# A float32 recommendation layer: the product of the squares by Strassen's scheme, with sums made by accumulating transfers

**Profile.** How to read it: one execution, slowest core, us unless ns; L and a number is a source line. 1 busy time by engine, 2 the same in 40 slices (tenths; PEclk the granted TensorE clock), 3 DMA queues, 4 the chain that set the end, 5 groups by cost and what they waited for, 6 DMA issues and landing times.

```text
span 294.4 us, 3222 instructions
## 1 busy us (share of the span) xinstructions
PE 289.0 (98%) x1267; PEld 235.3 (80%) x1267; DVE 166.3 (56%) x173; ACT 135.7 (46%) x166; POOL 0.2 (0%) x4
## 2 busy tenths in 40 slices
PE   7999999999999999999999999999999999999996
PEld 3788877688888888888888888888888888888885
DVE  3656369999876787986732332635432439322332
ACT  3337534435535623623646846848546424544000
POOL 0000000000000000000000000000000000000000
PEclk9999999999999999999999999999999999999999
DMA  6999998242424654439385452543510000000222
GB/s 204 375 372 372 366 308 261 100 135 79 145 77 142 192 175 131 133 109 340 133 311 188 144 179 107 156 167 107 178 38 1 0 1 2 0 0 0 86 94 107
DMA packets 31103, 44.26 MB, mean 150 GB/s; under 512 B 2288, under 2 KB 20976, under 8 KB 31088
## 3 DMA queue, kind: packets, MB, share of 16 engines
q1 hardware_dynamic: 30656, 43.53, 44.0%
q10 hardware_dynamic: 432, 0.52, 0.6%
HBM read 41.95 MB, written 2.10 MB: 150 GB/s over the span
## 4 chain that ended last, share of the span: by engine, by line
PE 80%; DMA 9%; DVE 6%; SPq 3%; issue 1%; ACT 1%; DVEq 0%; ACTq 0%
PE psum L260 65%; PE psum L359 15%; DMA w_raw<-linT 9%; DVE sta_lo L523 2%; SPq L211 2%; DVE sig L489 1%; DVE mov_lo L532 1%; ACT sta_hi L395 1%; DVE lin L544 0%; DVE s L544 0%; DVE tau L518 0%; SPq L199 0%; SPq L227 0%; DVE lin L624 0%; SPq L218 0%
## 5 line engine op out<-in xcount | busy, mean ns | idle before, releaser
L260 PE MATMUL psum<-mov_hi,sta_hi 128*128 128x512 f32 x352 | 136.0, 392 | 1.3 <-DVE s L544 0.5
L260 PE MATMUL psum<-mov_hi,sta_lo 128*128 128x512 f32 x352 | 135.0, 389 | 0.0
L260 PE MATMUL psum<-mov_lo,sta_hi 128*128 128x512 f32 x352 | 134.9, 389 | 0.0
L260 PEld LDWEIGHTS psum<-mov_hi,sta_hi 128*128 128x128 f32 x352 | 65.9, 188 | 18.7 <-issue 1.6
L260 PEld LDWEIGHTS psum<-mov_hi,sta_lo 128*128 128x128 f32 x352 | 66.0, 188 | 14.2 <-DVE sta_lo L553 0.4
L260 PEld LDWEIGHTS psum<-mov_lo,sta_hi 128*128 128x128 f32 x352 | 66.1, 188 | 13.4
L395 ACT CAST sta_hi<-w_raw 128x1024 fp32r<-128x1024 f32 x19 | 20.0, 1052 | 49.8 <-PE psum L260 35.3
L532 DVE TENSOR_TENSOR mov_lo<-x,mov_hi 128x1024 fp32r<-128x1024 f32 x35 | 42.7, 1220 | 0.0
L589 DVE TENSOR_TENSOR sta_lo<-sig,sta_hi 128x512 fp32r<-128x512 f32 x16 | 11.1, 693 | 54.0 <-ACT sta_hi L440 54.0
L523 DVE TENSOR_TENSOR sta_lo<-w_raw,sta_hi 128x1024 fp32r<-128x1024 f32 x19 | 23.2, 1223 | 20.6 <-ACT sta_hi L395 20.6
L435 ACT ACTIVATE mov_hi<-x 128x1024 fp32r<-128x1024 f32 x16 | 17.0, 1060 | 30.8 <-PE psum L260 30.8
(11 more groups left out here) (49 smaller groups left out, 192.5 us busy)
## 6 DMA issues: line engine op xcount, KB each, us to landing
x<-xT SPq DMA_DIRECT2D x31, 512.0 KB, 7.3
w_raw<-emb SPq DMA_DIRECT2D x35, 256.0 KB, 3.3
w_raw<-linT SPq DMA_DIRECT2D x35, 256.0 KB, 4.2
sig<-emb SPq DMA_DIRECT2D x16, 256.0 KB, 3.4
outT<-lin SPq DMA_DIRECT2D x7, 256.0 KB, 2.0
w_raw<-w1T SPq DMA_DIRECT2D x1, 1024.0 KB, 5.3
w_raw<-w2T SPq DMA_DIRECT2D x1, 1024.0 KB, 7.5
x<-xT SPq DMA_DIRECT2D x1, 256.0 KB, 3.3
```

The costliest lines, as they stand in the source:

```text
L260: return nc.tensor.matmul(psum[:, bank, :], sta[:, st, d * P:(d + 1) * P], mov[:, mt, :], start=start, stop=stop, skip_group_check=skip)
```

**Old kernel.**

| | us |
|---|---|
| median of 3 runs (lowest, highest) | 296.61 (296.48, 296.74) |
| the profiled execution | 296.16 |
| its span | 294.4 |
| TensorE busy | 289.0 (98%) |
| VectorE busy | 166.3 (56%) |
| ScalarE busy | 135.7 (46%) |

**Reference program.**

```python
# sae_features 1024x2048, emb 2048x512, linear_w 512x2048, mlp1_w and mlp2_w 512x512, all float32
sum_emb = sae_features @ emb
sum_sq = sae_features * sae_features @ (emb * emb)
interaction = 0.5 * (sum_emb * sum_emb - sum_sq)
h = relu(interaction @ mlp1_w.T + mlp1_b)
interaction_out = h @ mlp2_w.T + mlp2_b
linear_out = sae_features @ linear_w.T + linear_b
return linear_out + interaction_out
```

**Patch.** The product of the squares is made by the same scheme of seven products: Q_A to Q_G, four steps each, 28 steps of 12 matmuls (two banks of 128x512, k in two tiles), 336 matmuls for 384. The four blocks of x are squared once each in place (A12 and A11 are loaded again, A21 and A22 are still there), and their sums z1 to z4 are made by 16 transfers from SBUF to SBUF that add to their target, issued by GpSimd; a further pair makes t4, a sum of blocks of emb squared. VectorE makes the other sums of emb's blocks (t1 to t3). Bank sets of two alternate, and VectorE reads each product's two banks out when it is done. The splitting of u is placed between the steps (`U_ORDER`), and w1 and w2 are loaded once z4 is there. Eviction of P_G and the squaring of P_F's sum are moved into the second stage. In the first stage P_A and P_B change places, so that it begins with A12 B21 in place of A11 B11; the arena's layout is changed to suit.

The core of the diff, with its indentation cut:

```diff
-PA, PB, PC, PE_, PD, PF, PG = range(7)
+PB, PA, PC, PE_, PD, PF, PG = range(7)
...
 RING = 3
+QA, QB, QE, QC, QF, QD, QG = range(7)
+U_ORDER = (0, 1, 6, 7, 2, 3, 4, 5)
+Q_STEPS = 7 * STEPS
+Q_RING = 4
+Q_FRESH = (QA, QB, QC)
...
+q_mov_at = [RING_AT + 16, RING_AT + 24, RING_AT, RING_AT + 8]
+qm_hi = [at(f"qm_hi{r}", [P, 2, NB], q_mov_at[r], F32R) for r in range(Q_RING)]
+qm_lo = [at(f"qm_lo{r}", [P, 2, NB], q_mov_at[r] + 4, F32R) for r in range(Q_RING)]
+qs_hi = [at(f"qs_hi{r}", [P, 4, NH], RING_AT + 32 + 8 * r, F32R) for r in range(2)]
+qs_lo = [at(f"qs_lo{r}", [P, 4, NH], RING_AT + 36 + 8 * r, F32R) for r in range(2)]
+f22 = at("f22", [P, 8, NH], WRAW_AT)
+t1 = at("t1", [P, 8, NH], WRAW_AT + 8)
+f11 = at("f11", [P, 8, NH], WRAW_AT + 16)
+f21 = at("f21", [P, 8, NH], TAU_AT)
+f12 = at("f12", [P, 8, NH], TAU_AT + 8)
...
+u_hi = [at("u_hi0", [P, DT, NB], WRAW_AT + 16, F32R), at("u_hi1", [P, DT, NB], TAU_AT + 8, F32R)]
+u_lo = [at("u_lo0", [P, DT, NB], WRAW_AT + 8, F32R), at("u_lo1", [P, DT, NB], R21_AT, F32R)]
...
+def q_source(m):
+    i, j = divmod(m, STEPS)
+    return sig_part(j) if i == QC else x_part({QA: A11, QB: A12, QE: A11, QF: A21, QD: A12, QG: A22}[i], j)
+def f_source(p):
+    i, h = divmod(p, 2)
+    return {QA: f11, QB: f21, QE: f11, QC: t1, QF: f12, QD: f22, QG: f21}[i][:, 4 * h:4 * h + 4, :]
+def f_half(f, h):
+    return f[:, 4 * h:4 * h + 4, :]
...
+    def load_again(q, j, loaded):
+        sp.wait_ge(x_lo_ready, {A12: PD, A11: PF}[q] * STEPS + j)
+        kh, bh = X_HALVES[q]
+        k = kh * 8 + 2 * j
+        sp.dma_start(x_part(q, j), xT[k:k + 2, :, bh * NB:(bh + 1) * NB].rearrange("a p n -> p a n")
+                     ).then_inc(loaded[j], 16)
...
+        if 19 <= n < 19 + STEPS:
+            load_again(A12, n - 19, r12_loaded)
+        if 23 <= n < 23 + STEPS:
+            load_again(A11, n - 23, r11_loaded)
+        if n == 25:
+            sp.wait_ge(w_combined, w_combinings(PF * STEPS + STEPS - 1))
+            load_f(f11, 0)
+        if n == 26:
+            sp.wait_ge(w_combined, w_combinings(PG * STEPS + 1))
+            load_f(f21, 2)
+    sp.wait_ge(w_combined, w_combinings(PG * STEPS + 3))
+    load_f(f12, 1)
...
+    load_f(f22, 3)
+    sp.wait_ge(qx_lo_ready, (QE + 1) * STEPS)
+    for j in range(STEPS):
+        sp.wait_ge(z4_summed[j], 16)
+    sp.dma_start(w1_raw[:], w1T.rearrange("t p n -> p t n")).then_inc(w1_loaded, 16)
+    sp.dma_start(w2_raw[:], w2T.rearrange("t p n -> p t n")).then_inc(w2_loaded, 16)
...
+@block.gpsimd
+def _(gp):
+    def sum_z1(j):
+        gp.wait_ge(z1_begun, j + 1)
+        gp.wait_ge(r_squared[A22], j + 1)
+        gp.dma_start(sig_part(j), x_part(A22, j), accum_op=ALU.add).then_inc(z1_summed[j], 16)
+    def sum_z3(j):
+        gp.wait_ge(r_squared[A21], j + 1)
+        gp.wait_ge(r_squared[A11], j + 1)
+        gp.dma_start(x_part(A21, j), x_part(A11, j), accum_op=ALU.add).then_inc(z3_summed[j], 16)
+    def sum_z2(j):
+        gp.wait_ge(z1_summed[j], 16)
+        gp.wait_ge(z3_summed[j], 16)
+        gp.wait_ge(qx_lo_ready, j + 1)
+        gp.dma_start(x_part(A11, j), sig_part(j), accum_op=ALU.add).then_inc(z2_summed[j], 16)
+    def sum_z4(j):
+        gp.wait_ge(z2_summed[j], 16)
+        gp.wait_ge(qx_lo_ready, STEPS + j + 1)
+        gp.dma_start(x_part(A12, j), x_part(A11, j), accum_op=ALU.add).then_inc(z4_summed[j], 16)
+    def sum_t4(h):
+        gp.wait_ge(t2_ready, h + 1)
+        gp.wait_ge(qw_lo_ready, 2 * QB + h + 1)
+        gp.dma_start(f_half(f21, h), f_half(f11, h), accum_op=ALU.add).then_inc(t4_summed[h], 16)
+    for j in range(3):
+        sum_z3(j)
+    sum_z1(0)
+    sum_z1(1)
+    sum_z3(3)
+    sum_z2(0)
+    sum_z1(2)
+    sum_z2(1)
+    sum_z1(3)
+    sum_z2(2)
+    sum_z2(3)
+    sum_z4(0)
+    sum_z4(1)
+    sum_t4(0)
+    sum_z4(2)
+    sum_z4(3)
+    sum_t4(1)
...
+    for m in range(Q_STEPS):
+        i, j = divmod(m, STEPS)
+        p = m // 2
+        pe.wait_ge(qw_hi_ready, p + 1)
+        pe.wait_ge(qx_hi_ready, m + 1)
+        pe.wait_ge(qw_lo_ready, p + 1)
+        pe.wait_ge(qx_lo_ready, m + 1)
+        for d in range(2):
+            if j == 0 and i < 2:
+                pe.wait_ge(dve_evicted, dves(PD) - DT + 2 * i + d + 1)
+            elif j == 0:
+                if i in (QE, QF, QD):
+                    pe.wait_ge(q_read, {QE: 0, QF: 2, QD: 4}[i] + d + 1)
+                else:
+                    pe.wait_ge(u_ready, {QC: 0, QG: 2}[i] + d + 1)
+            for t in range(2):
+                mm = three(DT + i % 2 * 2 + d, qs_hi[p % 2], qs_lo[p % 2], m % 2 * 2 + t, d,
+                           qm_hi[m % Q_RING], qm_lo[m % Q_RING], t,
+                           start=i in Q_FRESH and j == 0 and t == 0,
+                           stop=j == STEPS - 1 and t == 1, skip=i not in Q_FRESH)
+            if d == 1:
+                mm.then_inc(q_step_done, 1)
+            elif j == STEPS - 1:
+                mm.then_inc(q_bank_summed, 1)
...
-        pe.wait_ge(u_hi_ready, (h + 1) * DT)
-        pe.wait_ge(u_lo_ready, (h + 1) * DT)
+        pe.wait_ge(u_hi_ready, BANKS if h else BANKS - 2)
+        pe.wait_ge(u_lo_ready, BANKS if h else BANKS - 2)
         for o in range(DT):
-            mlp_bank(o, w1_hi, w1_lo, u_hi, u_lo, h * DT, h * DT + o, 0, NB).then_inc(mlp1_summed, 1)
+            mlp_bank(o, w1_hi, w1_lo, u_hi[h], u_lo[h], 0, h * DT + o, 0, NB).then_inc(mlp1_summed, 1)
...
+    def begin_z1(j):
+        eng.wait_ge(x_combined, x_combinings(PD * STEPS + j))
+        nc.scalar.activation(sig_part(j), x_part(A21, j), ACT.Square).then_inc(z1_begun, 1)
+    def square_x(q, j):
+        if q == A12:
+            eng.wait_ge(r12_loaded[j], 16)
+        elif q == A11:
+            eng.wait_ge(r11_loaded[j], 16)
+        elif q == A21:
+            eng.wait_ge(x_combined, x_combinings(PF * STEPS + j))
+            eng.wait_ge(z1_begun, j + 1)
+        else:
+            eng.wait_ge(x_lo_ready, PG * STEPS + j)
+        nc.scalar.activation(x_part(q, j), x_part(q, j), ACT.Square).then_inc(r_squared[q], 1)
+    def square_f(f, b, h):
+        eng.wait_ge(f_loaded[b][h], 16)
+        nc.scalar.activation(f_half(f, h), f_half(f, h), ACT.Square).then_inc(f_squared[b], 1)
+    def u_leading(n):
+        h, o = divmod(U_ORDER[n], DT)
+        eng.wait_ge(u_ready, n + 1)
+        if n == 0:
+            eng.wait_ge(t4_summed[0], 16)
+            eng.wait_ge(t4_summed[1], 16)
+            eng.wait_ge(qw_lo_ready, 2 * (QE + 1))
+        if n == 2:
+            eng.wait_ge(qw_lo_ready, 2 * (QF + 1))
+        nc.scalar.copy(u_hi[h][:, o, :], s[:, U_ORDER[n], :]).then_inc(u_hi_ready, 1)
+    def q_leading(m):
+        i, j = divmod(m, STEPS)
+        p, h = divmod(m, 2)
...
+            if i in (QA, QB, QD):
+                eng.wait_ge(f_squared[{QA: 0, QB: 2, QD: 3}[i]], half + 1)
+            elif i == QG:
+                eng.wait_ge(t4_summed[half], 16)
+            elif i == QE:
+                eng.wait_ge(t2_ready, half + 1)
+            elif i == QC:
+                eng.wait_ge(t1_ready, half + 1)
+            else:
+                eng.wait_ge(t3_ready, half + 1)
+            if i in (QD, QG):
+                nc.scalar.mul(qs_hi[p % 2][:], f_source(p), -1.0).then_inc(qw_hi_ready, 1)
+            else:
+                nc.scalar.copy(qs_hi[p % 2][:], f_source(p)).then_inc(qw_hi_ready, 1)
+        if m < 2:
+            eng.wait_ge(step_done, SL_STEPS - 2)
+        elif m < Q_RING:
+            eng.wait_ge(step_done, SL_STEPS)
+        else:
+            eng.wait_ge(q_step_done, m - Q_RING + 1)
+        if i in (QA, QB, QG):
+            eng.wait_ge(r_squared[{QA: A11, QB: A12, QG: A22}[i]], j + 1)
+        else:
+            eng.wait_ge({QE: z2_summed, QC: z1_summed, QF: z3_summed, QD: z4_summed}[i][j], 16)
+        nc.scalar.copy(qm_hi[m % Q_RING][:], q_source(m)).then_inc(qx_hi_ready, 1)
...
+    for n in range(1, SL_STEPS):
+        leading(n)
...
+        if n in (20, 21):
+            begin_z1(2 * (n - 20))
+            begin_z1(2 * (n - 20) + 1)
+        if 22 <= n < 26:
+            square_x(A21, n - 22)
+        if n in (23, 24):
+            square_x(A12, n - 23)
+        if 25 <= n:
+            square_x(A11, n - 25)
+        if n in (26, 27):
+            square_f(f11, 0, n - 26)
+    for m in range(Q_STEPS):
+        if m == 0:
+            square_x(A22, 0)
+        q_leading(m)
+        if m == 0:
+            square_x(A22, 1)
+            square_x(A11, 3)
+        if m == 1:
+            square_f(f21, 2, 0)
+            square_x(A22, 2)
+        if m == 2:
+            square_f(f12, 1, 0)
+            square_x(A22, 3)
+        if m == 3:
+            square_x(A12, 2)
+            square_f(f22, 3, 0)
+        if m == 4:
+            square_x(A12, 3)
+            square_f(f21, 2, 1)
+        if m == 5:
+            square_f(f12, 1, 1)
+        if m == 6:
+            square_f(f22, 3, 1)
+        if m == 10:
+            evict(PG)
+        if m == 12:
+            square_sum(PF)
```

(221 more changed lines are left out.)

112 lines of the change are left out of this document (32 added, 80 removed).

**Predicted.** The prediction took TensorE to set the pace: 296.6 us less 10.9 for 48 matmuls fewer, plus 4.3 of new waits and nothing for the first stage, gave 290.0 us, range 286.0 to 297.0.

**Outcome.**

| | before | after |
|---|---|---|
| median (lowest, highest), us | 296.55 (296.03, 296.74) | 285.77 (285.41, 286.41) |
| the profiled execution, span | 294.4 | 284.2 |
| TensorE busy | 289.0 | 277.5 |
| VectorE busy | 166.3 | 196.2 |
| ScalarE busy | 135.7 | 153.8 |

What follows compares the result with a forecast made beforehand.

Steps and rivals of the forecast that it cites:

- The main cause: Second stage's products: TensorE sets the pace, so 48 matmuls fewer at 0.227 us each take 10.9 us off.
- the first stage with A12 B21 keeps its sizes: nothing: First stage, now beginning with A12 B21: sizes are kept, so the time there changes by nothing.
- the waits in the second stage: TensorE waits 2 to 3 us over steps 3 to 9, and some 1 to 2 us more elsewhere; 4.3 us in the sum.
- late sums or bunched evictions: Second stage: TensorE waits some 1 to 2 us more where an accumulated sum or a bunched eviction comes late.
- 23 forecast: ScalarE, second stage: eleven squares and the tiles make about 23 us of work up to step 6's tiles.
- the forecast's own sum for step 6: ScalarE has about 23 us of work to step 6's tiles; TensorE wants them after 16, head start some 5 us.
- 74 us of forecast work: VectorE, second stage: tiles, evictions, sums of squares and rests make about 74 us of work for 28 steps of 76 us.
- The way to the other side: Second stage: 18 accumulating transfers hardly overlap at 7.3 us each, sums some 18 us late, about 304 us; any slowdown had 0.17.

Runs made afterwards that it cites:

- the two parts alone: First stage's new order in the kernel before: 294.64 us, ratio 0.9948; squares by seven products with the old order, against the kernel before: 287.84 us, ratio 0.9714.

**Why the prediction was wrong, and which of its steps held.**

**The main cause held: 48 matmuls fewer.** The prediction took TensorE to set the pace, and 48 x 0.227 = 10.9 us off. With the plain squares merely two steps of k shorter, 48 matmuls fewer and nothing new, the kernel took 285.5 us for 296.3, 10.8 us less. The changed kernel took 285.8 for 296.6, the same gain, but that is partly chance: two further terms nearly cancel, 1.5 us gained in the first stage and 1.9 us lost in the second. The prediction had the first at nothing and the second at 4.3 us, so it came out 4.2 us too slow, at 290.0, with a range of 286.0 to 297.0 that just missed the time: 2.4 us of the 4.2 are the waits, 1.5 the first stage, and the rest is within the noise.

**The step that failed: "the first stage with A12 B21 keeps its sizes: nothing".** The sizes are kept, the order of evictions is not. Before, the third product P_C began on the bank set of P_B, the product just ended, and VectorE evicts that set (reads its four banks out) between its other work. These are its four evictions in the kernel before (start, length):

```profile
49.79 0.68 DVE L544 TENSOR_TENSOR s<-s,psum 128x512 f32<-128x512 f32 x1
...
51.52 0.68 DVE L544 TENSOR_TENSOR s<-s,psum 128x512 f32<-128x512 f32 x1
...
53.26 0.68 DVE L544 TENSOR_TENSOR lin<-lin,psum 128x512 f32<-128x512 f32 x1
...
54.99 0.68 DVE L544 TENSOR_TENSOR lin<-lin,psum 128x512 f32<-128x512 f32 x1
```

They start 1.73 us apart, while TensorE needs only six matmuls, 1.36 us, for a bank. So it was held at each of four banks. With P_B first, P_C takes the set that ScalarE emptied a product earlier, and VectorE's evictions of P_A run while TensorE is elsewhere. This order alone, put into the kernel before, gave 294.6 us for 296.2: 1.5 us. The trace of before showed it: "DVE s L544: 0.5, 1, 0.5" was in the list of waits, and I had copied it, used it as a sign of how little TensorE waits, and not asked whether the change touched it. The list also understated it, since three of the four gaps, 0.3 us each, are hidden under the drawn length of a matmul.

**The step that was mis-sized: the waits in the second stage.** Forecast were 2 to 3 us in steps 3 to 9, as ScalarE could not make the parts in time, and 1 to 2 us for late sums or bunched evictions; they went into the sum as 4.3 us, where the middle of the two is 4.0. The range began at 286.0 us, above the 285.7 that the sum gives with no wait at all. Measured were 1.9 us, at steps 4 and 8 nearly all. The place and the cause were right: with ScalarE's squares in steps 0 to 6 cut to slivers of 16 columns the kernel took 283.7 us, 1.9 us less than the change by the ratios, and no gap was left; with three casts more there it took 289.0. What was off:

- The length of an operation was taken from its row, 1.06 us, where the distance between two counts. In these rows (start, length) ScalarE's operations follow each other every 0.95 us:

```profile
168.32 1.05 ACT L613 CAST qm_hi<-x 128x1024 fp32r<-128x1024 f32 x1
169.27 1.06 ACT L560 ACTIVATE x<-x 128x1024 f32<-128x1024 f32 x1
170.24 1.04 ACT L564 ACTIVATE f<-f 128x1024 f32<-128x1024 f32 x1
171.18 1.04 ACT L613 CAST qm_hi<-x 128x1024 fp32r<-128x1024 f32 x1
```

  From its start at 154.10 us to the end of step 6's cast at 175.06, 22 operations took 21.0 us, against 23 forecast. With that the forecast's own sum for step 6 leaves no wait, for TensorE would want step 6 at about 159.3 + 16.3 = 175.7 us. The waits stood at steps 4 and 8, and there VectorE's rest, which the sum left out, ended last: step 4's cast ended at 169.37 us, its rest ran from 169.60 to 170.82, and TensorE went on at 171.07. VectorE's of the same size go at 1.14 us for a row of 1.22, so its 74 us of forecast work were 66.7 busy in the 78.4 us of the stage. The Trainium skill, "ScalarE: Activation LUTs", section "What ACT_TABLE_LOAD costs", has back-to-back ACTIVATEs overlap by about 93 ns; the trace agrees, with 0.10 us between 1.05 and 0.95.

- The 1 to 2 us for late accumulated sums did not come. ScalarE, which waits for every one of the transfers, shows no wait that a transfer ended in the second stage, and both of TensorE's waits ended with a rest of VectorE, not with an eviction. By the page the queue of the 18 took 17.6% of the 284.2 us, 50.0 us of all 16 engines or 2.8 us each, and a load of the same 512 KB, by the plain queue's 39.34 MB in 42.1%, 1.6 us. From 160 to 200 us the transfer engines were full (share 1.03 at 199 GB/s), yet they came in time: the last sum that ScalarE's first cast of u waits for was issued at 182.3 us and landed 15.6 us later, at 197.9, and that cast began at 201.6.

**The way to the other side did not come.** It was that transfers which hang on one another would each take 7.3 us and hardly overlap, for about 304 us. They did take that long and longer from issue to landing (medians of 7.1 to 13.5 us by group), but they overlapped: 14 of the 18 were issued between 157.6 and 182.3 us, 1.9 us apart on average. How much slower they could be before the time moves was not tried; the spare time read above, 3.7 us, is one trace's.

What stays open: the two parts alone sum to 10.0 us, the whole to 10.6 to 10.8. The intervals allow it. The trace of the changed kernel with the old order put back has 3.2 us of gaps in the first stage, the kernel before 2.1; why is not known.

**What to carry to other kernels.**

Where a change reorders work, look first at which engine empties each buffer set, and how long before the set is wanted again: a mere swap of two products was worth 1.5 us here, with every size kept. Sum an engine's work by the distance between two of its operations in a busy stretch, not by the length of one (0.95 against 1.05 us on ScalarE here), and count in the operation of the other engine that must follow it. Find TensorE's gaps by the starts of its matmuls, since waits shorter than the drawn length do not show. A slow stretch of TensorE costs only what the next wait does not give back: 1.6 us of slow matmuls made the time some 0.6 us longer here, by an estimate. Sums that lie off the path can be given to accumulating transfers, if each has its own time to land, here up to 15.6 us.

**What the runs showed of the hardware.**

- An accumulating transfer from SBUF to SBUF took 1.74 times the transfer engines' time that the plain queue took for the same bytes: 9.44 MB in 50.0 us, 189 GB/s, against 39.34 MB in 119.6 us, 329 GB/s. The two are averages over packets of different sizes (3.6 and 1.2 KB), and no run had one kind alone.
- The granted clock of TensorE fell after short gaps, in some executions. In the profiled execution of the kernel with three more casts TensorE ran without a break from 57 to 164.4 us, then had gaps of 0.3, 1.0 and 2.2 us up to 173.7; from 174.8 to 178.2 us matmuls came 0.43 us apart, the lower of its two levels, 1.2 GHz, and then again 0.23 us, the full 2.4. In two of that kernel's four executions the clock stayed at 1.00. In the profiled execution of the changed kernel itself, with gaps of 0.85 and 0.70 us, it stayed at 1.00 too. The eight slow matmuls took 1.6 us more than at the full level, but the next wait was shorter by most of it, so that about 0.6 us was lost.
